# Attention in plain fp32 products, with the two heads of a pair added in one PSUM bank

## The edit

Rounded and remainder halves are given up: weights, context, normalised rows, keys, queries, values and probabilities are kept once, in fp32, and each product is one plain fp32 product over 128 rows. Queries of a head are kept with zeros in the other head's 64 rows, values with zeros in the other head's 64 columns, so that both heads of a pair read the same keys and add into the same PSUM bank, which VectorE copies out once. The copies of keys and queries by DMA go, and the extra copies of values and z; copies out of PSUM are spread anew over VectorE and ScalarE. Every engine has a new order, the warm-up too, weights are loaded a turn ahead into two buffers, and counters run over all 32 steps. `reach(eng, s, n)` waits only if n is above zero. The stage for masks that reach into the future (`attention_all_keys`) reads the one row tile in place of two.

The core of the diff; declarations, renamed counters and loads are left out:

```diff
-        xh, xl = sb("xh", [P, KT, T], F32R), sb("xl", [P, KT, T], F32R)
+        xt = sb("xt", [P, KT, T])
...
-        kk = sb("kk", [P, 2, 2, 2, S], F32R)
-        qq = sb("qq", [P, 2, 2, S], F32R)
+        kk = sb("kk", [P, 4, S])
+        qq = sb("qq", [P, 4, 2, S])
+        vv = sb("vv", [P, 2, QT * 4, P])
...
-        ph, pl = sb("ph", [P, 2, S_ALL], F32R), sb("pl", [P, 2, S_ALL], F32R)
+        pt = sb("ptr", [P, 2, S_ALL])
...
 (GpSimd)
+            def clear_queries():
+                pool.memset(qq[:], 0.0).then_inc(s_zero, 1)
+            def clear_values():
+                pool.memset(vv[:], 0.0).then_inc(s_zero, 1)
...
+            def step(p):
+                go = there(p)
+                if p == 0:
                     power(2)
+                if p == 1:
+                    diagonals(2, B)
+                go(probs, 1, EVEN)
+                if p == 1:
                     power(3)
+                go(probs, 1, ODD)
...
 (TensorE: project)
-                        terms = [(a_[:, kt, tokens], w_[:, kt, :]) for kt in range(KT)
-                                 for a_, w_ in ((ch, wv_h), (ch, wv_l), (cl, wv_h))]
-                        for g, (a_, w_) in enumerate(terms):
-                            last = pe.matmul(dst[:, m * 2 * P:(m + 1) * 2 * P], a_, w_, start=(g == 0), stop=(g == len(terms) - 1))
+                        for kt in range(KT):
+                            last = pe.matmul(dst[:, m * 2 * P:(m + 1) * 2 * P], ct[:, kt, tokens], wv_s[:, turn % 2, kt, :], start=(kt == 0), stop=(kt == KT - 1))
...
-                    terms = [(w_[:, c, which, kt, :], a_[:, kt, tokens]) for kt in range(KT)
-                             for w_, a_ in ((wkq_h, high_in), (wkq_h, low_in), (wkq_l, high_in))]
-                    for g, (w_, a_) in enumerate(terms):
-                        last = pe.matmul(dst, w_, a_, start=(g == 0), stop=(g == len(terms) - 1))
+                    rows = ct if which == K_ else xt
+                    for kt in range(KT):
+                        last = pe.matmul(dst, wkq_s[:, turn % 2, c, which, kt, :], rows[:, kt, b * S:(b + 1) * S], start=(kt == 0), stop=(kt == KT - 1))
...
 (TensorE: scores)
-                    for g in range(2):
-                        last = pe.matmul(dst, qq[:, u % 2, s, tile], kk[:, u % 2, s, g, 0:S_W[t]], start=(g == 0), stop=(g == 1))
+                    last = pe.matmul(sps[:, where, col:col + S_W[t]], qq[:, g % 4, s, t * P:(t + 1) * P], kk[:, g % 4, 0:S_W[t]], start=True, stop=True)
...
 (TensorE: weighted)
-                pe.wait_ge(s_za, at(turn, s_za, n))
+                if s == EVEN:
+                    reach(pe, s_ze, g)
...
-                terms = [(j, p_) for j in range(QT) for p_ in (ph, pl)]
-                for g, (j, p_) in enumerate(terms):
-                    last = pe.matmul(zps[:, j * P:S], vv[:, u // 2 % 2, j * 4 + n % 4, :], p_[:, n % 2, T_OFF[j]:T_OFF[j] + T_W[j]],
-                                     start=(g == 0), stop=(g == len(terms) - 1))
+                for j in range(QT):
+                    last = pe.matmul(zps[:, j * P:S], vv[:, g // 2 % 2, j * 4 + n % 4, :], pt[:, n % 2, T_OFF[j]:T_OFF[j] + T_W[j]],
+                                     start=(s == EVEN and j == 0), stop=(s == ODD and j == QT - 1))
...
 (TensorE: one step)
+                go(transposes, 0, EVEN, 0)
+                go(transposes, 0, EVEN, 1)
+                go(values, 2)
+                go(transposes, 0, EVEN, 2)
+                go(scores, 2, EVEN, 3)
+                go(transposes, 0, ODD, 0)
+                go(scores, 2, EVEN, 2)
+                go(scores, 2, EVEN, 0)
                 go(keys, 3)
+                go(transposes, 0, ODD, 2)
+                go(scores, 2, ODD, 3)
+                go(transposes, 0, ODD, 1)
                 go(queries, 3)
                 go(scores, 2, ODD, 0)
                 go(scores, 2, ODD, 2)
+                go(weighted, 0, EVEN)
                 go(weighted, 0, ODD)
...
 (ScalarE)
+            def values_out(g):
+                act.wait_ge(s_proj[V_], g + 1)
...
+                dst = vv[:, g // 2 % 2, c * 8:(c + 1) * 8, :].rearrange("p (a r) (h n) -> p a (r h) n", r=2, h=2)[:, :, 0::3, :]
+                act.activation(dst, pps[:, bank(V_, g), :].rearrange("p (a r n) -> p a r n", r=2, n=DH), ACT.Copy).then_inc(s_out[V_], 1)
...
+                act.activation(pt[:, n % 2, o:o + w], tps[:, (n + m) % 2, 0:w], ACT.Copy).then_inc(s_pt[m], 1)
...
 (VectorE)
+            def keys_out(g):
+                dve.wait_ge(s_proj[K_], g + 1)
+                reach(dve, s_sc[LAST_S[ODD]], 2 * (g - 4) + 2)
+                dve.tensor_scalar(kk[:, g % 4, :], pps[:, bank(K_, g), :], bias[:, g // NU * 2 + g % 2, K_:K_ + 1], None, ALU.add).then_inc(s_out[K_], 1)
...
+                for s in range(2):
+                    rows = slice(s * DH, (s + 1) * DH)
+                    last = dve.tensor_scalar(qq[rows, g % 4, s, :], pps[rows, bank(Q_, g), :], bias[rows, g // NU * 2 + g % 2, Q_:Q_ + 1], None, ALU.add)
...
-            def probs_low(turn, u, s, m):
...
-            def z_add(turn, u, s):
...
+            def z_out(g):
+                dve.wait_ge(s_z, 2 * g + 2)
+                reach(dve, s_zo[g % 2], 16 * (g // 2))
+                dve.tensor_copy(zz[:, g % 2, :], zps[:]).then_inc(s_ze, 1)
```

More of the change, by code:

```diff
@@ L126, in attention_seen_keys @@
[L126 to L129, removed]
+        NU = 2 * B
+        NG = HQ * NU
+        K_, Q_, V_ = 0, 1, 2
+        EVEN, ODD = 0, 1
         S_TILES = {0: (0, 1), 2: (2,), 3: (3,)}
         S_PART = (0, 0, 2, 3)
+        s_const, s_mask, s_later, s_fut, s_low, s_tile = (sem(n) for n in ("s_const", "s_mask", "s_later", "s_fut", "s_low", "s_tile"))
@@ L132, in attention_seen_keys @@
+        s_x, s_c = ([sem(f"{n}{b}") for b in range(B)] for n in ("s_x", "s_c"))
+        s_wkq, s_wv = ([sem(f"{n}{k}") for k in range(2)] for n in ("s_wkq", "s_wv"))
+        s_gp, s_zero, s_tab = sem("s_gp"), sem("s_zero"), sem("s_tab")
+        s_bn, s_agg, s_ve, s_rstd, s_xn = (sem(n) for n in ("s_bn", "s_agg", "s_ve", "s_rstd", "s_xn"))
+        s_xt, s_xe = sem("s_xt"), sem("s_xe")
+        s_proj, s_out = ([sem(f"{n}_{w}") for w in "kqv"] for n in ("s_proj", "s_out"))
         s_sc, s_max = ({i: sem(f"{n}{i}") for i in S_TILES} for n in ("s_sc", "s_max"))
@@ L133, in attention_seen_keys @@
         s_exp = sem("s_exp")
[L134 to L135 removed]
+        s_t, s_pt = ([sem(f"{n}{m}") for m in range(3)] for n in ("s_t", "s_pt"))
+        s_nm, s_rc, s_nrm, s_z, s_ze = (sem(n) for n in ("s_nm", "s_rc", "s_nrm", "s_z", "s_ze"))
         s_zo = [sem("s_zo0"), sem("s_zo1")]
[L138 to L139 removed]
@@ L140, in attention_seen_keys @@
[L140 to L149, removed]
@@ L173, in attention_seen_keys, with reach, bank, there @@
-        AHEAD = 4
-        def pair(turn, p, last):
+        FIRST_T, LAST_T = (0, 0), (2, 1)
+        FIRST_S, LAST_S = (3, 3), (0, 2)
+        FIRST_EX, LAST_EX = (3, 2), (0, 0)
+        FIRST_PT, LAST_PT = (0, 0), (2, 2)
+        FIRST_MX, LAST_MX = (3, 1), (0, 2)
+        FIRST_OF_TWO = (1, 1)
+        def reach(eng, s, n):
+            if n > 0:
+                eng.wait_ge(s, n)
+        def bank(which, g):
+            return (which + 1 + g) % 2
+        def there(p):
             def go(op, ahead, *which):
-                if 0 <= p + ahead < (NU if last else NU + AHEAD):
-                    op(turn, p + ahead, *which)
-            return go
@@ L182, in schedule @@
[L182 to L188, removed]
+                if 0 <= p + ahead < NG:
+                    op(p + ahead, *which)
+            return go
         block = ctx.enter_context(nc.Block())
@@ L214, in _ @@
             rows_in(3)
[L216 to L251, removed]
@@ L253, in _ @@
-            schedule(sp, step)
+            context_in(3)
+            weights_in(1)
+            for g in range(NG):
+                if g % NU == 0 and 1 < g // NU + 1 < HQ:
+                    weights_in(g // NU + 1)
+                sp.wait_ge(s_ze, g + 1)
+                turn, b = g // NU, g % NU // 2
+                sp.dma_start(zt.rearrange("(a c) p t -> a c p t", c=2)[turn, g % 2, :, b * S:(b + 1) * S], zz[:, g % 2]).then_inc(s_zo[g % 2], 16)
             for k in range(2):
-                sp.wait_ge(s_zo[k], C[s_zo[k]] * (HQ + 1))
+                sp.wait_ge(s_zo[k], 16 * NG // 2)
@@ L287, in split_v @@
[L287 to L293 removed]
             def diagonals(first, end):
+                if first == 0:
+                    pool.wait_ge(s_gp, 3)
@@ L318, in probs @@
                     pool.tensor_tensor(e, e, rc[:, n % NSB, i:i + 1].to_broadcast([P, S_W[i]]), ALU.mult).then_inc(s_nrm, 1)
[L320 to L362 removed]
+            clear_queries()
+            power(0)
+            clear_values()
+            diagonals(0, 1)
+            power(1)
+            probs(0, EVEN)
+            diagonals(1, 2)
+            probs(0, ODD)
+            def step(p):
+                go = there(p)
+                if p == 0:
```

(366 more changed lines are left out.)

341 lines of the change are left out of this document (65 added, 276 removed).

## What the kernel has to compute

```python
q = einsum('bpm,hmd->bphd', layernorm(x), W_Q) + b_Q      # x (4, 512, 256), 16 heads of 64
k = einsum('bpm,hmd->bphd', ctx_1024, W_K) + b_K
v = einsum('bpm,hmd->bphd', ctx_1024, W_V) + b_V
scores = einsum('bqhd,bkhd->bhqk', q, k) / 8
scores = where(causal, scores, -1e5) + mask
pattern = softmax(scores, axis=-1)
z = einsum('bkhd,bhqk->bqhd', v, pattern)
x = x + einsum('bqhd,hdm->bqm', z, W_O) + b_O
# then x = x + shared_ffn(x) + top-1 of 8 experts (ternary weights, expert width 512)
```

## Where the time went without the edit

| | us |
|---|---|
| median of 3 runs | 699.22 (697.74 to 703.2) |
| the profiled execution, its time | 699.34 |
| its span | 697.6 |
| TensorE busy | 594.4 (85%) |
| VectorE busy | 526.3 (75%) |
| ScalarE busy | 451.4 (65%) |
| GpSimd busy | 414.9 (59%) |

### One profiled run, no edit

The page is one execution under the profiler, slowest core; times in us unless marked ns, Lnnn a source line. Parts: engine busy times, 40 slices in busy tenths (PEclk is TensorE's granted clock), DMA queues, the critical chain, the costliest instruction groups (busy, mean ns, idle before and its releaser), DMA issues. The chain is left out here.

```text
span 697.6 us, 12422 instructions
## 1 busy us (share of the span) xinstructions
PE 594.4 (85%) x3681; PEld 525.6 (75%) x3682; DVE 526.3 (75%) x1490; ACT 451.4 (65%) x1146; POOL 414.9 (59%) x484
## 2 busy tenths in 40 slices
PE   3779999999999999999999842847886976899974
PEld 2658999899999999999999632746775855788863
DVE  5978998988889898898888940586778334478746
ACT  2668888898989898889888830422322576256532
POOL 5757678756587656786666711898999354000044
PEclk9989999999999999999999985979999559799999
DMA  8845666668666686666666206934571053133225
GB/s 300 215 108 136 167 159 160 164 163 207 167 156 168 156 212 157 169 158 165 158 166 158 85 31 222 373 132 149 211 256 71 1 217 124 31 100 98 84 84 181
DMA packets 57776, 108.41 MB, mean 155 GB/s; under 512 B 7353, under 2 KB 30959, under 8 KB 57455
## 3 DMA queue, kind: packets, MB, share of 16 engines
q1 hardware_dynamic: 56175, 103.43, 53.7%
q0 software_dynamic: 1536, 4.20, 1.8%
HBM read 38.63 MB, written 18.64 MB: 82 GB/s over the span
## 5 line engine op out<-in xcount | busy, mean ns | idle before, releaser
L318 POOL TENSOR_TENSOR sc<-sc,rc 128x128 f32<-128x128 f32 (+3 forms) x256 | 176.4, 720 | 113.1 <-DVE rc L709 113.1
L548 ACT ACTIVATE sc<-sc,nm 128x128 f32<-128x128 f32 (+3 forms) x256 | 140.5, 552 | 0.0
L689 DVE CUSTOM_DVE_ANT_0 sc<-sps,madd 128x512 f32<-128x512 f32 (+3 forms) x256 | 119.6, 486 | 23.1 <-PE sps L434 21.2
L715 DVE TENSOR_TENSOR pl<-tps,ph 128x512 fp32r<-128x512 f32 (+1 forms) x192 | 111.4, 594 | 13.8 <-ACT ph L559 13.4
L434 PE MATMUL sps<-kk,qq 128*128 128x128 f32 (+3 forms) x512 | 106.8, 331 | 2.8 <-DVE mx L689 2.8
L559 ACT ACTIVATE ph<-tps 128x512 fp32r<-128x512 f32 (+1 forms) x192 | 96.5, 520 | 16.5 <-PE tps L449 15.8
L449 PE MATMUL tps<-ident,sc 128*128 128x128 f32 x640 | 94.4, 277 | 7.6 <-DVE pl L715 5.0
L434 PEld LDWEIGHTS sps<-kk,qq 128*128 128x128 f32 x512 | 81.8, 192 | 11.4 <-DVE mx L689 3.3
L449 PEld LDWEIGHTS tps<-ident,sc 128*128 128x128 f32 x640 | 74.4, 142 | 16.2 <-DVE pl L715 7.0
L1240 POOL TENSOR_SCALAR below<-ww,half_size 128x256 bf16<-128x256 f32 (+1 forms) x54 | 84.5, 1577 | 1.4 <-DVE size L1623 1.4
L462 PE MATMUL zps<-ph,vv 128*128 128x512 f32 (+3 forms) x256 | 79.5, 321 | 1.3 <-DVE pl L715 1.3
(11 more groups left out here) (177 smaller groups left out, 1444.9 us busy)
## 6 DMA issues: line engine op xcount, KB each, us to landing
kk<-kqt SPq DMA_DIRECT2D x128, 256.0 KB, 4.5
qq<-kqt SPq DMA_DIRECT2D x128, 128.0 KB, 2.4
ww<-in_w SPq DMA_DIRECT2D x18, 512.0 KB, 8.1
zt<-zz SPq DMA_DIRECT2D x32, 256.0 KB, 2.8
zs<-zt SPq DMA_DIRECT2D x8, 1024.0 KB, 7.0
s<-scales SPq DMA_DIRECT2D x1, 3456.0 KB
rows_in<-zero SPq DMA_DIRECT2D x1, 2944.0 KB, 14.4
hb<-rows_in SPq DMA_DIRECT2D x23, 128.0 KB, 2.0
```

The costliest lines, as they stand in the source:

```text
L318: pool.tensor_tensor(e, e, rc[:, n % NSB, i:i + 1].to_broadcast([P, S_W[i]]), ALU.mult).then_inc(s_nrm, 1)
L548: last = act.activation(e, e, ACT.Exp, bias=nm[:, n % NSB, i:i + 1], scale=SCALE, accum_out=rs[:, n % NSB, i:i + 1])
L689: last = dve.tensor_tensor_reduce(out=sc[:, n % NSB, S_OFF[i]:S_OFF[i] + S_W[i]], in0=sps[:, where, col:col + S_W[i]], in1=madd[:, b, S_OF ...
L715: dve.tensor_tensor(pl[:, n % 2, o:o + w], tps[:, (n + m) % 2, 0:w], ph[:, n % 2, o:o + w].bitcast(F32), ALU.subtract).then_inc(s_pl[m], 1)
```

## A guess before measuring

TensorE was taken to bound attention: 32 steps, each 5.1 us longer in plain fp32, add 163 us, and the warm-up gives back 10: 699 + 163 - 10 = 852 us. Predicted 850 us, 826 to 872 in 8 of 10 cases.

## On the chip

Run time went up by 17.6%.

| | before | after |
|---|---|---|
| median, us | 701.21 (697.74 to 704.7, 4 runs) | 827.02 (819.48 to 829.69, 4 runs) |
| ratio | | 1.176 (95%: 1.169 to 1.182) |
| span of the profiled execution, us | 697.6 | 825.5 |
| TensorE, VectorE, ScalarE, GpSimd busy, us | 594, 526, 451, 415 | 737, 406, 370, 332 |

The account below looks back on a forecast made before the run.

Parts of the forecast that it names:

- TensorE bounds the attention and the other engines' relief brings nothing in the steps: Attention steps: TensorE's busy tenths stand at 9, the others' below; removing halves, splitting and DMA copies only adds slack.
- a plain product is two records, 3.8 times the price of a rounded one: TensorE products in attention: 0.44 us for 256 columns, 1.7 ns a column against 0.45 ns rounded.
- the zero halves of qq and vv: Scores and weighted values: zero halves still stream in full, 2560 columns each of a step's 8192.
- A price of one record per product: Rival for plain products: 0.22 us per 256 columns, a 9.5 us step, kernel 631 us; faster given 0.03.
- a step grows by 5.1 us: Attention, one pair of heads of one batch: from 11.3 to 16.4 us, adding 163 us over 32 steps.
- the warm-up gives back 10 us: First 60 us: TensorE stood idle some 21 us; without the splitting, 10 us comes back.
- the rest of the kernel stays: Behind the attention: no change counted; the sum 699 + 163 - 10 has no term for it.

## Afterwards

### Why the prediction was right in its cause and too high in its size

The main cause of the outcome: TensorE was the limit of the attention's steps before, and a plain fp32 product costs it 1.67 ns a column where a rounded one costs 0.455 ns (0.233 us for 512). A step (one pair of heads of one batch) went from 19456 rounded columns to 8192 plain ones, and from 11.48 to 15.98 us. With the products alone made plain, in the old order with all the old splitting and copies, the step was 15.98 us as well and the kernel took 839.6 us, 1.187 times the time before (1.180 to 1.194); the full change took 827.0 us, 1.176 times (1.169 to 1.182).

The Trainium skill, page "FP8 and Floating Point Precision", section "TensorE Precision Notes", says that true fp32 takes four passes through the array, one for each product of high and low parts. The trace agrees as to the price: 1.67 ns is four cycles of 2.4 GHz, at a granted clock of 1.00; it shows no passes, only two records for one plain product.

Point by point:

- That TensorE bounds the attention and the other engines' relief brings nothing in the steps: right. VectorE's load fell from 67 to 45 us in 100 between the kernel with the products alone changed and the full change, the DMA engines' share from 0.50 to 0.05, and the step did not move. The reading given for it was weaker than the forecast put it: it took the other engines' busy tenths to stand below 9, but VectorE's and ScalarE's stand at 8 and 9. What tells TensorE from them is that it alone had no idle time (a window of the kernel before: us; busy time and count of TensorE, of its weight loads, of VectorE, ScalarE and GpSimd; granted clock, DMA share, GB/s):

```profile
200.00:300.00 100.00, 100.00 (x663) 91.52 (x662) 89.76 (x277) 88.82 (x235) 71.57 (x97) 1.00 0.68 167
```

- That a plain product is two records, 3.8 times the price of a rounded one, and that the zero halves stream in full: right; 1.67 over 0.455 is 3.7, and the 2560 columns of the scores and of the weighted values took 4.33 and 4.31 us. A price of one record per product, the way to a faster kernel that the forecast named, is refuted by the same numbers.
- That a step grows by 5.1 us: this is the term that was mis-sized. It measured 4.50 us. The new step was put at 16.4 us and is 15.98. The columns and the transposes were near enough (13.9 and 2.0 us forecast, 15.98 - 2.18 = 13.80 and 2.18 measured), but 0.5 us was added because the old step had that much beyond its sum, and the new step has nothing of the kind: products and transposes fill it. In the old step it was no idle time either, as no row of its timeline has any; with transposes at 2.18 us, its 19456 columns took 9.30 us, on average 0.48 ns and not 0.455. Such an excess belongs to the old stream of products and did not carry over. The old step was put at 11.3 us, by counting 53 half-steps in a window of 300 us, and is 11.48 from start to start; 300 us hold 52.3 half-steps of that length, and a count in a window can be off by one at its edges. 0.6 us over 32 steps is 19 us.
- That the warm-up gives back 10 us: too little. 32 x 4.50 us is 144 us, but the attention grew by only 124 us, so the ends gave back 20. TensorE's idle time in the attention, nearly all of it at the two ends, fell by 12.4 us, from 29.8 to 17.4 (in the first 60 us from 21.4 to 14.7). The other 7 us or so are busy time, which grew by 136.6 us and not by 144. In the first 60 us the granted clock was 0.91 before and 1.00 after, which goes with that; no run takes it apart.

The windows (us; busy time and records of TensorE; granted clock, DMA share and GB/s) show it, each over the first 60 us and over the whole attention. Of the kernel before:

```profile
0.00:60.00 60.00, 38.57 (x194) 0.91 0.68 191
0.00:413.30 413.30, 383.52 (x2464) 0.99 0.65 163
```

And of the kernel after:

```profile
0.00:60.00 60.00, 45.35 (x168) 1.00 0.33 116
0.00:537.50 537.50, 520.14 (x2208) 1.00 0.09 32
```

- Which part of the change filled the ends is told apart only in part. With the products alone changed, the idle time of the first 60 us was 17.4 us, between the two, and the attention ended 9.4 us later than with the full change. With the full change, but scores and weighted values rounded, it was 16.2 us. So longer products fill some of the old waits by themselves, and the rest of the change (the new warm-up, the new order, the copies that are gone) fills more; which of these it is was not tried.
- That the rest of the kernel stays: nearly. It took 3.7 us longer, with the same work, at a lower granted clock (below).

The forecast was 850 us, 826 to 872; the sum had 163 - 10 = 153 us of loss, and the measured 127.9 us between the traces is that less 19 us (step) and 10 us (ends), plus 3.7 us (rest). The measured median, 827.0 us, stands at the edge of the range; on the 699.2 us from which the forecast started, the ratio gives 822 us, just under it.

### What to carry to other kernels

Count what the engine that sets the time streams, in its own price per column, before judging a simplification: here 8192 columns at 1.67 ns lose against 19456 at 0.455 ns, because three rounded products of halves (two where the halves of one operand share the 128 rows or columns) are cheaper than one plain product. Work taken from engines that only wait for the bound one gives nothing, however much it is; VectorE and DMA were relieved by a third and by nine tenths for the same 15.98 us. Take a step's length from start to start of one repeated instruction, and do not carry what one stream takes beyond its sum over to another: 0.5 us a step in the old one, which had no idle time, was not there in the new one.

### What the runs showed of the hardware that was not expected

A single start can mislead where the stream goes over from transposes to rounded products. Before, the first rounded product of 512 columns behind eight transposes kept the next one off for 0.31 us (251.38 to 251.69), and later ones for 0.23 us, which looks like a cost of going over. But the eight transposes ahead of it took 0.79 us by their starts, and eight ahead of a plain product take 0.87 us (299.84 to 300.71). Together it is 0.79 + 0.31 = 1.10 us, and 0.87 + 0.23 is 1.10 us too: the start between them lies 0.08 us earlier, and nothing is lost. So it is with the scores and weighted values rounded in the new order: two transposes and a lone product of 512 columns took 0.13 + 0.32 us there (301.21, 301.34, 301.66), against 0.22 + 0.23.

The part behind the attention took 284.3, 288.0 and 293.4 us (before, after, and with the products alone changed) for the same 1217 product records and the same 166 to 167 us of VectorE work. The mean granted clock of TensorE there was 0.86, 0.84 and 0.83, a mix of its two levels of 2.4 and 1.2 GHz (the window of before begins 1.7 us behind the last product of the attention; from that product on it is 0.85). In the changed kernel, TensorE had 5.10 us of work from 540 to 560 us, and the clock there was 0.51, nearly all at the lower level. The work of the same stretch does not settle the clock, though: from 670 to 690 us the engine had 18.59 us of work and the clock was 0.50, the lower level, after 10 us with 4.73 us of work in them. The windows of the changed kernel's rest and of these 20 us, and then the rest of before:

```profile
538.00:826.00 288.00, 216.95 (x1217) 184.81 (x1217) 166.41 (x405) 110.72 (x261) 137.54 (x112) 0.84 0.42 142
670.00:690.00 20.00, 18.59 (x111) 17.07 (x112) 6.69 (x22) 9.48 (x16) 4.54 (x3) 0.50 0.01 1
```

```profile
415.00:698.00 283.00, 210.89 (x1217) 180.32 (x1217) 166.21 (x404) 110.76 (x261) 136.88 (x112) 0.86 0.43 145
```

So a few microseconds of a difference between two traces can lie in code that neither changed; whether the attention ahead of it has a part in that was not tried.
